# Copies of 125 partitions issued as two: 112 partitions and 13

## What was changed

Each copy of that table becomes two copies: one of partitions 0 to 111, and one of partitions 112 to 124. That makes 32 copies more. The bytes, the DRAM layout and the waits at the ends stay as they are, with the semaphore counts raised to match.

```diff
--- before.py
+++ after.py
@@ -191,6 +191,9 @@
     return [m.kept.enter_context(nc.semaphore(f"{ph.name}_landed{s}")) for s in range(count)]
 
 
+STRIPES = (slice(0, 112), slice(112, LANES))
+
+
 def row_of(vector, partitions):
 
     return vector.rearrange("(a n) -> a n", a=1).to_broadcast([partitions, vector.shape[0]])
@@ -786,7 +789,10 @@
             sp.dma_start(records[:, 0:first], edges[:, 0:first]).then_inc(first_records, 16)
             sp.dma_start(records[:, first:], edges[:, first:]).then_inc(other_records, 16)
             logits.load(sp)
-            for tile, source in ((m.x[:, :, :], table.rearrange("(p b) f -> p b f", p=LANES)), (m.gin_w[:, 0, :], w1),
+            for stripe in STRIPES:
+                sp.dma_start(m.x[stripe, :, :], table.rearrange("(p b) f -> p b f", p=LANES)[stripe, :, :])\
+                    .then_inc(loaded, 16)
+            for tile, source in ((m.gin_w[:, 0, :], w1),
                                  (m.gin_w[:, 1, :], w2), (m.gin_b1[:, :], b1.rearrange("(n a) -> n a", a=1)),
                                  (b2_t[:, :], row_of(b2, LANES)), (m.gin_gamma[:, :], row_of(gamma, LANES)),
                                  (m.gin_beta[:, :], row_of(beta, LANES)), (m.gin_eps[:, :], row_of(eps, LANES))):
@@ -796,7 +802,7 @@
             with nc.allow_non_contiguous_dma("weights of the equivariant layer"):
                 for tile, source in copies:
                     sp.dma_start(tile, source).then_inc(placed, 16)
-            sp.wait_ge(loaded, 16 * 9)
+            sp.wait_ge(loaded, 16 * 10)
             sp.wait_ge(placed, 16 * len(copies))
 
         @block.scalar
@@ -847,7 +853,7 @@
                     dve.wait_ge(other_records, 16)
                     logits.dve(dve)
                     chain = Chain(dve, base_step)
-                    dve.wait_ge(loaded, 16 * 9)
+                    dve.wait_ge(loaded, 16 * 10)
                     chain(dve.tensor_scalar(m.gin_eps[:, :], m.gin_eps[:, :], 1.0, None, ALU.add))
                     chain(dve.tensor_tensor(m.base[:, :, :], m.x[:, :, :], per_column(b2_t[:, :]), ALU.add))
 
@@ -1107,9 +1113,10 @@
             for g in range(len(QUADS)):
                 blocks = blocks_of([g])
                 sp.wait_ge(up_ready, g + 1)
-                sp.dma_start(table.rearrange("(p b) f -> p b f", p=LANES)[:, blocks, :],
-                             up[:, blocks, :]).then_inc(stored, 16)
-            sp.wait_ge(stored, 16 * len(QUADS))
+                for stripe in STRIPES:
+                    sp.dma_start(table.rearrange("(p b) f -> p b f", p=LANES)[stripe, blocks, :],
+                                 up[stripe, blocks, :]).then_inc(stored, 16)
+            sp.wait_ge(stored, 16 * len(STRIPES) * len(QUADS))
 
 
 SKIP = 5 * MUL
@@ -1388,9 +1395,10 @@
                 sp.dma_start(qkv_bias[:, n * D:(n + 1) * D], row_of(bias, LANES)).then_inc(weights_in, 16)
             for q, blocks in enumerate(QUADS):
                 sp.wait_ge(kv_ready, units_of(q)[-1] + 1)
-                sp.dma_start(table.rearrange("(p b) f -> p b f", p=LANES)[:, at(blocks), :], kv[:, at(blocks), :])\
-                    .then_inc(stored, 16)
-            sp.wait_ge(stored, 16 * len(QUADS))
+                for stripe in STRIPES:
+                    sp.dma_start(table.rearrange("(p b) f -> p b f", p=LANES)[stripe, at(blocks), :],
+                                 kv[stripe, at(blocks), :]).then_inc(stored, 16)
+            sp.wait_ge(stored, 16 * len(STRIPES) * len(QUADS))
 
         @block.tensor
         def _(pe):
@@ -1765,9 +1773,12 @@
             sp.wait_ge(self.taken_dve, (high + 1) // 2)
             sp.wait_ge(self.taken_act, high // 2)
             blocks = range(triple(low)[0], triple(high - 1)[-1] + 1)
-            sp.dma_start(self.table.rearrange("(p b) f -> p (b f)", p=LANES)[:, blocks[0] * WIDE:(blocks[-1] + 1) * WIDE],
-                         self.m.h[:, blocks[0]:blocks[-1] + 1, :].rearrange("p b f -> p (b f)")).then_inc(self.stored, 16)
-        sp.wait_ge(self.stored, 16 * len(parts))
+            for stripe in STRIPES:
+                sp.dma_start(
+                    self.table.rearrange("(p b) f -> p (b f)", p=LANES)[stripe, blocks[0] * WIDE:(blocks[-1] + 1) * WIDE],
+                    self.m.h[stripe, blocks[0]:blocks[-1] + 1, :].rearrange("p b f -> p (b f)"))\
+                    .then_inc(self.stored, 16)
+        sp.wait_ge(self.stored, 16 * len(STRIPES) * len(parts))
 
     def spread_dve(self, dve):
 
@@ -2410,9 +2421,10 @@
                 blocks = range(QUADS[quads[0]][0], QUADS[quads[-1]][-1] + 1)
                 sp.wait_ge(out_dve, half + 1)
                 sp.wait_ge(out_act, half + 1)
-                sp.dma_start(x_out.rearrange("(p b) f -> p b f", p=LANES)[:, blocks[0]:blocks[-1] + 1, :],
-                             m.x[:, blocks[0]:blocks[-1] + 1, :]).then_inc(stored, 16)
-            sp.wait_ge(stored, 32)
+                for stripe in STRIPES:
+                    sp.dma_start(x_out.rearrange("(p b) f -> p b f", p=LANES)[stripe, blocks[0]:blocks[-1] + 1, :],
+                                 m.x[stripe, blocks[0]:blocks[-1] + 1, :]).then_inc(stored, 16)
+            sp.wait_ge(stored, 32 * len(STRIPES))
 
 
 class Memory:
```

## The program it belongs to

```python
x = _layernorm(x + _L0_gnn_ref(x, edge_index, ...), axis=-1)          # GIN: sums of neighbours, two dense layers
x = _layernorm(x + _L1_gnn_ref(x, edge_attr_4, edge_attr_8, ...), axis=-1)  # equivariant messages
x = _layernorm(x + _L2_gnn_ref(x, edge_index, ...), axis=-1)          # attention over edges, 8 heads
x = _layernorm(x + _L3_gnn_ref(x, edge_index, ..., edge_attr_3, ...), axis=-1)  # three GAT convolutions
# each gathers rows of a node table by edge, weighs them, and sums them by node:
agg = jax.ops.segment_sum(h[src], dst, num_segments=h.shape[0])
# one GAT convolution:
h = x @ W
alpha = jax.nn.leaky_relu((h @ a_src)[s] + (h @ a_dst)[d] + al_e, 0.2)
ex = jnp.exp(alpha - jax.ops.segment_max(alpha, d, num_segments=n)[d])
out = jax.ops.segment_sum(h[s] * (ex / denom[d])[:, None], d, num_segments=n)
```

## Baseline

| | before |
|---|---|
| median of 3 runs | 7780.38 us (7778.92 to 7783.39) |
| profiled execution, own time | 7781.67 us |
| span of the profile | 7780.0 us |
| mean granted TensorE clock | 0.777 |
| busy: PE, DVE, ACT, POOL | 68%, 70%, 29%, 71% |
| hardware queue q1 (the sync queue's copies among them) | 11560 packets, 31.55 MB, 1.1% of 16 engines' span |
| software queue q0 (indirect gathers and scatters) | 198080 packets, 392.29 MB, 18.9% |

### Profiler output for the unedited kernel

The page is one execution under the profiler, slowest core; times in us unless marked ns, Lnnn a source line. Parts: engine busy times, 40 slices in busy tenths (PEclk is TensorE's granted clock), DMA queues, the critical chain, the costliest instruction groups (busy, mean ns, idle before and its releaser), DMA issues. The chain is left out here.

```text
span 7780.0 us, 155319 instructions
## 1 busy us (share of the span) xinstructions
PE 5323.1 (68%) x27545; PEld 4214.2 (54%) x27546; DVE 5422.5 (70%) x17374; ACT 2236.5 (29%) x9078; POOL 5517.1 (71%) x5788
## 2 busy tenths in 40 slices
PE   0399714444478888866666477777688888677776
PEld 0155313333344444555555477776578777576775
DVE  9999822222278888766666677777677777677776
ACT  1288600000021111222222233333333333333333
POOL 5777777777657777567777477777477776577774
PEclk9999855555578888789999778888677777688887
DMA  1000021111111111133333222222122222122221
GB/s 75 6 7 7 7 76 53 53 53 53 47 48 51 51 51 51 43 99 105 105 105 105 69 55 55 55 55 55 45 54 54 54 54 50 49 55 55 55 55 42
DMA packets 210121, 430.19 MB, mean 55 GB/s; under 512 B 96110, under 2 KB 112073, under 8 KB 208766
## 3 DMA queue, kind: packets, MB, share of 16 engines
q0 software_dynamic: 198080, 392.29, 18.9%
q1 hardware_dynamic: 11560, 31.55, 1.1%
q10 hardware_dynamic: 144, 3.41, 0.1%
HBM read 402.34 MB, written 24.53 MB: 55 GB/s over the span
## 5 line engine op out<-in xcount | busy, mean ns | idle before, releaser
L591 POOL DMA_INDIRECT gat_rows<-gat_table,gat_index x2496 | 2355.3, 944 | 968.4 <-issue 693.6
L591 POOL DMA_INDIRECT attention_rows<-attention_table,attention_index x832 | 786.2, 945 | 344.9 <-issue 253.0
L591 POOL DMA_INDIRECT equivariant_rows<-equivariant_table,equivariant_index x832 | 809.2, 973 | 307.7 <-issue 246.6
L591 POOL DMA_INDIRECT gin_rows<-in_x,gin_index x832 | 794.3, 955 | 267.5 <-issue 252.3
L395 POOL DMA_INDIRECT edges_by_receiver<-record,index x781 | 762.5, 976 | 285.6 <-issue 237.2
L653 PE MATMUL gat_sums<-gat_rows,gat_weighted 128*125 128x129 f32 x4992 | 944.2, 349 | 22.2 <-DVE gat_weighted L2156 11.2
L653 PE MATMUL gin_sums<-gin_rows,gin_onehot 128*125 128x128 f32 x1664 | 424.4, 434 | 758.9 <-DMA gin_rows<-in_x,gin_index 740.2
L2037 PE MATMUL gat_turned_bank<-ident,gat_other 128*125 128x128 f32 x2496 | 534.1, 346 | 593.1 <-DVE gat_other L2085 591.1
L653 PEld LDWEIGHTS gat_sums<-gat_rows,gat_weighted 128*125 128x125 f32 x4992 | 845.7, 254 | 97.2 <-DVE gat_weighted L2156 92.9
L653 PEld LDWEIGHTS gin_sums<-gin_rows,gin_onehot 128*125 128x125 f32 x1664 | 363.9, 322 | 819.3 <-DMA gin_rows<-in_x,gin_index 800.7
L2053 PEld LDWEIGHTS gat_terms_bank<-node_terms,gat_turned 125*128 125x128 f32 x4992 | 756.8, 231 | 0.0
(11 more groups left out here) (387 smaller groups left out, 10566.7 us busy)
## 6 DMA issues: line engine op xcount, KB each, us to landing
gat_rows<-gat_table,gat_index POOLq DMA_INDIRECT x2496
gin_rows<-in_x,gin_index POOLq DMA_INDIRECT x832, 2.5
equivariant_rows<-equivariant_table,equivariant_index POOLq DMA_INDIRECT x832, 2.5
attention_rows<-attention_table,attention_index POOLq DMA_INDIRECT x832
edges_by_receiver<-record,index POOLq DMA_INDIRECT x782, 2.1
records<-edges_by_receiver SPq DMA_DIRECT2D x1, 6400.0 KB, 19.2
gat_table<-h SPq DMA_DIRECT2D x12, 383.8 KB
edges_by_receiver<-records SPq DMA_DIRECT2D x1, 3328.0 KB, 20.9
```

Of the source, the lines that this page charges most:

```text
L591: pool.indirect_dma_start(out=rows[:, j, :], out_offset=None, in_=table, in_offset=bass.IndirectOffsetOnAxis(ap=index[:, j:j + 1], axis=0))\
```

## A guess before measuring

The prediction took store tails, where all engines wait on copies using few DMA engines, as the bound. Ends sum to 38 us, the load's 1 us gain offsetting 1 us of issues: 7780.4 - 38 = 7742 us, range 7731 to 7758.

## On the chip

New time over old: 0.9941, so faster.

The changed kernel took 7737.02 us (median of 6 executions, 7733.24 to 7738.53), the kernel before 7782.38 us beside it (6 executions, 7778.92 to 7786.03). The ratio is 0.9941, with a 95% interval of 0.9929 to 0.9953: 45 us faster, or 0.6%. The profiled execution took 7735.27 us, with a span of 7734.0.

A forecast was written before the change was run, and what follows sets the result against it.

The forecast's parts named there:

- The cause: At phase ends all engines wait for the last store to land; copies of 125 partitions lack DMA engines, not bandwidth.
- 112 partitions use all 16 engines: In the striped copies, 112 partitions, a multiple of 16, were taken to use all 16 DMA engines.
- GAT tables: Ends of the three GAT tables: 7 us expected to go at each, 21 us in all.
- The reading that the vector engine's last work ends part way into the landing: At the second GAT table's end, the gap after that work is 8.7 us, of which 7 should go.
- Attention table: End of the attention table's stores: 10 us to go, from a sync-queue wait of 14.0 us.
- Output: End of the output's stores: 5.5 us to go, from a sync-queue wait of 10.6 us.
- Equivariant table: End of the equivariant table's stores: 1.5 us to go, from a sync-queue wait of 3.9 us.
- Load of the nodes: Start of the GIN phase, beside gathers that keep their pace: a gain of 0 to 5 us, counted as 1.
- The cost of 32 more issues: Added issues, ahead of the last wait but for one each behind it: a cost of about 1 us.
- The other side: At the stores, 13 partitions on one engine end as late as before; issues add some 5 us: 7785 us; within 0.2% had 0.08.

## Afterwards

### Why the prediction was right on the cause and mis-sized terms of its sum

The prediction was 7742 us, with a range of 7731 to 7758 and a chance of 0.89 for faster; the measured time is 7737.02 us. It expected 38 us to go, and 45 went. Below, the idle stretch at the end of a phase is the time in which PE, DVE, ACT and POOL all stand still, from the end of the phase's last work to the start of the next phase's first.

**The cause, as predicted and shown.** The kernel became 45 us faster because its stores now use most of the 16 DMA engines instead of 5. Each phase ends at a barrier that waits until its table has landed, with all engines idle. With one copy of 125 partitions the DMA share in these stretches stood at 0.29 to 0.31 (5 of 16 engines, 107 to 112 GB/s); with 112 and 13 partitions it is 0.72 to 0.85 (216 to 265 GB/s), and the sync queue's waits on store data fell from 55.9 to 11.5 us. With two copies again, but each of all 125 partitions and half of the columns, the share stayed at 0.33 and the time at 0.9998 of the kernel before. So it is the number of partitions in a copy that counts, and not the number or the size of the copies. That 112 partitions use all 16 engines, which the prediction took without a run, is borne out by the share of 0.98 (307 GB/s) while the first store of the output is in flight.

**Which number of partitions.** 125 ran on 5 engines, 62 on 2 (share 0.13), 29 on one (0.07) and 124 on 4 (0.26). These are the largest numbers up to 16 that divide the partitions. The Trainium skill states this rule in DMA: Bandwidth & Descriptors, section Why a DMA increments its semaphore by 16 and not by 1: of the slowest dimension on each side of a copy, here the partitions, it "picks the largest k ≤ 16 that divides both of those dim sizes". By that rule the traces agree at 125, 124, 62 and 29 partitions.

**GAT tables, 21 us predicted, 19.3 measured.** The idle stretches behind them fell from 7.3, 8.7 and 8.3 us to 1.4, 1.8 and 1.8. The reading that the vector engine's last work ends part way into the landing and bounds what can be gained held.

**Attention table, 10 us predicted, 14.3 measured.** This term was mis-sized, and it is the largest miss. The prediction took the wait of 14.0 us and left some 4 us of it standing as a fixed latency of the last landing. In the changed kernel that latency is off the path: the issue of the table's last store ends at 3309.5 and the sync queue waits 1.7 us for it, while the vector engine works until 3313.3; the next phase begins at 3313.8. In the kernel before that work ended at 3314.7, and the next phase began at 3329.5. The issues of the table's stores before and after (shortest, median and longest in ns, start of the first and the last), and from the kernel before the last issue and the next phase's first work:

```profile
L1391 SPq DMA_DIRECT2D attention_table<-equivariant_nodes_kv x7: 249/257/4672, 3297.7 to 3310.2; - x7
...
L1399 SPq DMA_DIRECT2D attention_table<-equivariant_nodes_kv x14: 308/392/1107, 3296.4 to 3309.1; - x14
...
3310.21 4.67 SPq L1391 DMA_DIRECT2D attention_table<-equivariant_nodes_kv  x1
...
3329.52 0.38 ACT L603 COPY attention_index<-receiver 128x4 int32<-128x4 int32 x3 [27.83 <-PEq L166]
```

An issue of 4.67 us, where the shortest takes 0.25, goes with a backlog of stores. But it is not where the gain lies: the last store did not come later before (12.5 us after the first, against 12.7 now), and its issue ended at 3314.9, only 0.2 us behind the vector engine's last work. The stretch of 14.8 us that went was transfer and landing.

**Output, 5.5 us predicted, 7.5 measured.** The span's last stretch fell from 12.4 to 4.9 us. The prediction left 5.1 us of the wait of 10.6 standing; the wait on the output's store is 2.6 us now. So the part that stays was put too high here too.

**Equivariant table, 1.5 us predicted, 2.3 measured.** The idle stretch fell from 4.6 to 2.3 us.

**Load of the nodes, 1 us predicted, nothing measured.** With the load alone put back to one copy the kernel took 7733.64 us, 0.9942 of the kernel before, against 0.9941 with it in stripes. The gathers beside the load keep their pace: from the first gather of the GIN phase to the first of the equivariant phase there are 1114.7 us with the load whole and 1114.8 us with it in stripes.

**The cost of 32 more issues, 1 us predicted, not measured by itself.** The fourteen issues of the attention table take 6.3 us together, the seven of before took 8.7, the last of them alone 4.67. At the other ends the last stripe's issue begins 0.35 to 0.76 us behind the one before it, 2.3 us at five ends together; that is a bound on the cost, and it is in the gains above already. In the sum the 1 us for the issues and the 1 us for the load cancelled, which is luck.

The ends together gave 43.4 us of the 46.0 between the two profiled spans; 1.4 us of the rest lie ahead of the first gather, where the change has not acted yet, and 1.2 us are not placed.

**The other side.** The prediction's strongest way to no gain was a remainder that runs on one engine. It did not happen with 13 partitions: if one engine had carried all 13 and its 7 of the 112, it would hold 16% of the 3.2 MB of the attention table, some 23 us at 22 GB/s, but the next phase begins 17.5 us after the table's first store. The danger is real, though. With cuts of 63 and 62 and of 96 and 29 partitions the idle stretch behind the first GAT table was 14.9 and 9.9 us, against 7.3 with one copy and 1.4 with 112 and 13, and with 124 and 1 it was 14.0 us behind the second table, against 8.7 with one copy and 1.8 with 112 and 13.

### What to carry to other kernels

Where a transfer lies on the path, divide the GB/s of its stretch by the DMA share times 16: a low share at the usual rate per busy engine, 19 to 25 GB/s here, means that the copy lacks engines, and its number of partitions is the thing to change. Choose a cut by its busiest engine, which is the sum of partitions over engines of both copies: 112 and 13 or 80 and 45 give 8 partitions to it, 125 whole 25, 96 and 29 give 35. Price the end of a phase by its idle stretch and not by the wait of the queue alone, and where work follows the last store, expect that work to hide its latency.

### What the runs showed of the hardware that was not expected

- A wait on store data can shrink without a gain. With every copy in two halves of the columns the waits fell from 55.9 to 42.2 us and the kernel took 7776.77 us, against 7778.15 before. At the second GAT table the last issue ended 10.22 us after the first began, against 6.60 with one copy each, and the wait began that much later. The sum of the waits alone would have promised 14 us.
- A backlog need not show in the issues. With the GAT table's stores cut at 96 and 29 partitions no issue took over 0.34 us, though one engine's share of the transfer left all others idle for 9.9 us; the whole backlog stood in the wait, 11.3 us.
- Two copies with few engines share those engines, rather than taking others. Two copies of 125 partitions in flight gave a share of 0.33. Cut into 63 and 62 partitions, the first GAT table took 25.5 us from its first store to the next phase. By the estimate of shared engines, 31 partitions for each of 2 engines plus 7 of the other copy on the same engines are 30.4% of 1.64 MB, 22.6 us at 22 GB/s; the 2.9 us left over were not taken apart.
- The rate of a busy engine is nearly the same for all: 112 GB/s at a share of 0.30, 265 at 0.85 and 26 at 0.07 are 23, 19 and 23 GB/s per busy engine. With the halves of the columns it was 19 (99 GB/s at 0.32) at the second GAT table.
